# A graph network's message table: the bias added by VectorE on eviction in place of a bias matmul and ScalarE's copy

### What is the reference?

```python
etypes = jnp.argmax(edge_feat, axis=1)
h = node_feat
for _ in range(4):                                    # STEPS
    trans = jnp.einsum('nd,tod->tno', h, W_edge) + b_edge[:, None, :]
    msg = trans[etypes, src]
    a = jax.ops.segment_sum(msg, dst, num_segments=N)
    h = _gru_cell(a, h, W_ih, W_hh, b_ih, b_hh)
...
# second layer: attention over the same edges (segment max, exp, two segment sums)
```

### What does the change do?

In steps 0 to 2 the bias matmul of each table tile is gone. VectorE adds the bias, which already lies in SBUF on all partitions (`be_s`), as it moves the tile from PSUM to the staging buffer; it does so in its program ahead of the remainders. ScalarE no longer evicts the tiles, and its copies of the states now stand ahead of the stores that it issues. The table made before step 0 is left as it was.

```diff
 def next_table(s, u):                       # ScalarE
...
+    act.wait_ge(s_tn, v + 1)
     for t in ts_:
-        i = s * NT + tile_seq[s].index(t)
-        slot = (NT + i) % SLOTS
-        act.wait_ge(s_tb, i + 1)
-        act.wait_ge(s_tw[slot], 16 * ((NT + i) // SLOTS))
-        act.activation(tabst[0:ROWS[t], slot, :], ps[0:ROWS[t], 7 if t == ts_[0] else 5, :], ACT.Copy).then_inc(s_tbe, 1)
+        r, at = ROWS[t], P * (t - ts_[0])
+        last = act.activation(hs[(s + 1) % 2][0:r, t, 0, :], ps[0:r, 6, at:at + P], ACT.Copy)
+    last.then_inc(s_hi, 1)
     for t in ts_:
         i = s * NT + tile_seq[s].index(t)
         slot = (NT + i) % SLOTS
         act.wait_ge(s_tbe, i + 1)
         act.dma_start(tabs[(s + 1) % 2][...], tabst[0:ROWS[t], slot, :]).then_inc(s_tw[slot], 16)
-    act.wait_ge(s_tn, v + 1)
-    for t in ts_:
-        r, at = ROWS[t], P * (t - ts_[0])
-        last = act.activation(hs[(s + 1) % 2][0:r, t, 0, :], ps[0:r, 6, at:at + P], ACT.Copy)
-    last.then_inc(s_hi, 1)
...
 def next_rows(s, u):                        # TensorE
...
-    mm(at, h_t[:, P * t:P * t + ROWS[t]], we_s[:], start=True, stop=False)
-    mm(at, sel[:, 0:ROWS[t]], be3[:], start=False, stop=True).then_inc(s_tb, 1)
+    mm(at, h_t[:, P * t:P * t + ROWS[t]], we_s[:], start=True, stop=True).then_inc(s_tb, 1)
...
 def parts_of(s, u):                         # VectorE, steps 0 to 2
...
+    for t in ts_:
+        i = s * NT + tile_seq[s].index(t)
+        slot = (NT + i) % SLOTS
+        dve.wait_ge(s_tb, i + 1)
+        dve.wait_ge(s_tw[slot], 16 * ((NT + i) // SLOTS))
+        tt(tabst[0:ROWS[t], slot, :], ps[0:ROWS[t], 7 if t == ts_[0] else 5, :], be_s[0:ROWS[t], :], ALU.add).then_inc(s_tbe, 1)
     dve.wait_ge(s_hi, v + 1)
```

### What does the profiler show before the change?

The page is one execution under the profiler, slowest core; times in us unless marked ns, Lnnn a source line. Parts: engine busy times, 40 slices in busy tenths (PEclk is TensorE's granted clock), DMA queues, the critical chain, the costliest instruction groups (busy, mean ns, idle before and its releaser), DMA issues.

```text
span 2320.7 us, 23224 instructions
## 1 busy us (share of the span) xinstructions
PE 1669.7 (72%) x9092; PEld 1128.3 (49%) x9210; DVE 666.2 (29%) x1529; ACT 278.1 (12%) x626; POOL 1515.1 (65%) x1549
## 2 busy tenths in 40 slices
PE   6215229999788999888999888999563565555565
PEld 2215114444565566554566555566452454445554
DVE  7069830000321012121012221012212333433333
ACT  3000000000211011111001111001003111111110
POOL 0766147773663777774777774777763777777772
PEclk9555559999898999888999888989666556566656
DMA  5973214454243655443655444654113222222221
GB/s 192 384 267 112 74 66 137 136 150 138 87 129 118 191 175 169 138 134 117 198 164 174 134 125 132 184 152 123 52 48 78 58 55 57 61 62 55 64 58 32
DMA packets 137073, 288.92 MB, mean 124 GB/s; under 512 B 36374, under 2 KB 77166, under 8 KB 135552
## 3 DMA queue, kind: packets, MB, share of 16 engines
q1 hardware_dynamic: 48288, 146.26, 20.1%
q0 software_dynamic: 49120, 92.36, 15.4%
q10 hardware_dynamic: 39552, 48.76, 5.8%
HBM read 228.64 MB, written 58.62 MB: 124 GB/s over the span
## 4 chain that ended last, share of the span: by engine, by line
POOL 47%; PE 21%; issue 16%; DVE 9%; ACTq 4%; DMA 1%; ACT 1%; another core or an unknown queue 0%; POOLq 0%; DVEq 0%; SPq 0%
POOL wide L764 30%; POOL wide L773 16%; PE ps L1288 8%; ACTq L932 3%; DVE wide L1837 3%; DVE wide L1841 2%; PE ps L1291 2%; PE ps L1352 2%; PE ps L1312 2%; PE ps L1331 1%; PE ps L1016 1%; PE ps L1467 1%; POOL tab_a L745 1%; PE ps L1353 0%; ACT wide L917 0%
## 5 line engine op out<-in xcount | busy, mean ns | idle before, releaser
L1288 PE MATMUL ps<-wide 128*128 128x512 bf16 (+1 forms) x2616 | 652.6, 389 | 64.6 <-DMA wide<-tab_a 41.9
L764 POOL DMA_INDIRECT wide<-tab,idx x502 | 493.1, 982 | 243.1 <-issue 150.9
L764 POOL DMA_INDIRECT wide<-tab0b,idx x502 | 488.6, 973 | 205.4 <-issue 152.4
L773 POOL DMA_INDIRECT wide<-tab_h,src_i x391 | 394.4, 1009 | 155.6 <-issue 118.3
L1312 PE MATMUL ps<-wide 128*128 128x64 f32 (+7 forms) x2288 | 333.8, 308 | 215.9 <-DVE wide L1805 86.4
L1288 PEld LDWEIGHTS ps<-wide 128*128 128x128 bf16 (+1 forms) x2700 | 264.7, 100 | 385.6 <-issue 110.9
L1312 PEld LDWEIGHTS ps<-wide 128*128 128x128 f32 x2288 | 330.3, 227 | 234.0 <-DVE wide L1805 87.5
L745 POOL DMA_INDIRECT tab_a<-wide x140 | 136.3, 973 | 113.7 <-DVE wide L1941 71.3
L1805 DVE TENSOR_TENSOR wide<-iota,rel_s 128x896 f32<-128x896 f32 x72 | 77.8, 1081 | 240.6 <-PE ps L1312 240.6
L1352 PE MATMUL ps<-we_s,h_t 128*128 128x512 f32 (+1 forms) x150 | 98.6, 745 | 58.3 <-DVE h_t L1891 57.8
L1467 PE MATMUL ps<-wide 128*128 128x64 f32 (+7 forms) x866 | 133.5, 324 | 0.0
(11 more groups left out here) (218 smaller groups left out, 1431.3 us busy)
## 6 DMA issues: line engine op xcount, KB each, us to landing
wide<-tab_a SPq DMA_DIRECT2D x180, 640.0 KB, 4.1
tab_a<-zeros ACTq DMA_DIRECT2D x9, 3200.0 KB, 25.7
tab0b<-wide ACTq DMA_DIRECT2D x48, 256.0 KB, 2.5
wide<-tab_k SPq DMA_DIRECT2D x10, 1024.0 KB, 4.8
wide<-tab,idx POOLq DMA_INDIRECT x502
wide<-tab0b,idx POOLq DMA_INDIRECT x502
wide<-tab_h,src_i POOLq DMA_INDIRECT x391, 2.6
tab<-wide SPq DMA_DIRECT2D x24, 256.0 KB, 2.0
```

Of the source, the lines that this page charges most:

```text
L764: pool.indirect_dma_start(g_msg[:, n % RINGS * HALF + k - k0, :], None, tabs[s % 2], bass.IndirectOffsetOnAxis(idx0[:, k:k + 1], 0)).then_ ...
L773: pool.indirect_dma_start(edge[:, slot, :], None, tab_h, bass.IndirectOffsetOnAxis(src_i[:, k:k + 1], 0)).then_inc(s_farr[j % RINGS * 2 + ...
L1288: last = mm(ps[:, bank, :], hs[s % 2][0:rows, c, v, :], ring[0:rows, q % AR, i, :], start=(g == begun_at[x] and v == 0), stop=(g == done_a ...
```

### How long did it take before?

| what | value |
| --- | --- |
| time, median of 3 runs | 2321.47 us (2319.38 to 2323.47) |
| the profiled execution | 2322.57 us, span 2320.7 us |
| busy, whole span | TensorE 1669.7 us, VectorE 666.2, ScalarE 278.1, GpSimd 1515.1 |
| stretch 540 to 727 us (second half of step 0) | 21 of the 75 bias matmuls |
| stretch 727 to 1047 us (gathers of step 1) | GpSimd busy 243.22 us in 250 instructions, and 75.9 us of issue gaps between them |
| stretch 1047 to 1071 us (end of step 1) | 4 bias matmuls, granted TensorE clock 0.93 |
| stretch 1360 to 1413 us (end of step 2) | 8 bias matmuls, granted TensorE clock 0.84 |
| the bias matmul, L1353, x75 | 379/381/634 ns (least/median/most) |
| ScalarE's eviction, L917, x75 | 591/597/598 ns |

### Did it help?

Change in run time: -0.97%.

The change made the kernel faster by more than forecast: 2296.72 us median (2294.54 to 2302.95, 4 runs), beside 2320.51 us for the kernel before in the same session; the ratio is 0.9903, 95% interval 0.9887 to 0.9919. The forecast was 2307 us, its range 2299 to 2317 us; the measured time lies 2.3 us under it. In the kernel after the table matmul is L1346, the transposes L1349, the GRU matmuls L1325 to L1335, the dense sums L1282, the gathered rows' sums L1306, ScalarE's copies L915, VectorE's addition L1904 and the remainders L1909.

The account below looks back on a forecast made before the run. The prediction took TensorE to bound the kernel through the second half of step 0. Its terms were summed to 15 to 16 us, less 1 us for other waits, giving 2307 us, range 2299 to 2317 us.

Parts of the forecast that it names:

- TensorE bounds the second half of step 0: From 540 to 727 us in step 0, GpSimd waits 46.5 us for row matmuls and TensorE 15.0 us for remainders.
- nine waiting units: Units where TensorE waits for the remainders: about 1.1 us saved each with the bias matmuls, 10 us for nine.
- two others: Two further units, beside the nine waiting ones, were to give 0.9 us.
- the wait's saving: Per waiting unit, remainders begin about 1.0 us after the table matmuls end, which gives some 0.5 to 0.75 us.
- 2 to 3 us in the first two units of step 0: First two units of step 0, in a chain through VectorE at a low clock: 2 to 3 us gained.
- in the middle of steps 1 and 2 nothing is won: Middle of steps 1 and 2: gathers leave no room, 243.2 us busy and 75.9 us issue gaps in 320 us.
- the ends of steps 1 and 2: Where the last gathered rows have landed and TensorE closes the chain: about 1.3 and 2.5 us gained.
- later stores: Each step's last store issued some 0.3 us later, after the copies and slower addition: minus 0.9 us in all.
- The sum of the forecast: All terms over the kernel: 15 to 16 us gained, less 1 us for what other waits absorb.
- The way to slower: Additions queue in VectorE's program behind work waiting on TensorE, delaying tiles about 0.1 us, step ends more: 2327 us.

### Why was the prediction right in direction and too small?

**The main cause.** The kernel got faster by 23.8 us (2320.51 to 2296.72 us), nearly all of it in step 0, where TensorE is what the gathers wait for. There a shorter hand-over between the units and 21 matmuls fewer give about 10 us directly, and TensorE, which then stood still for less time, ran at the full clock for more of it, which gives up to 8.8 us more. Two records of each kernel, for the stretch from the third unit's GRU matmuls to the first gather of step 1:

| mean of two records | before | after | difference |
| --- | --- | --- | --- |
| start of the program to the first gather | 57.8 us | 57.0 us | -0.8 |
| first gather to the third unit's GRU matmuls | 514.0 us | 509.7 us | -4.3 |
| the stretch, at full clock | 140.2 us | 130.2 us | -10.0 |
| the stretch, cost of the lower clock | 16.5 us | 7.7 us | -8.8 |
| first gather of step 1 to the end | 1591.9 us | 1592.6 us | +0.7 |

The differences add up to the 23.2 us between the mean spans (2320.35 and 2297.15 us). Single records differ more than the means show: from the first gather of step 1 to the end the kernel after took 1595.9 us in one and 1589.3 us in the other, the kernel before 1592.8 and 1591.1. The two parts of the stretch are worked out: (1 - granted clock) x length is taken as the cost of the clock, the most that it can be, and what is left as the length at full clock.

That the waits cost clock as well as their own length is shown by one run: with six matmuls of no use put into each of eight of these waits, the kernel before took 2310.38 us, by the ratio 0.38% less (0.23 to 0.54%), at an unchanged full-clock length of 140.6 us, with the clock of the stretch at 0.94 in place of 0.89. The places agree: behind waits of some 1.84 us the clock fell to 1.2 GHz four and two times in the two records of the kernel before, and behind the same waits at 1.06 us, or filled, never; what was left of the lower clock in the kernel after came for the greater part behind two or three waits of 3.1 us for the gates' result, which the change left alone. The Trainium skill, "TensorE: Matmul & The Clock Gate", section "What's actually happening", states that the engine is throttled by default and that activity releases it; the run with the waits filled agrees. The same section says that the gate's count runs freely, so that one kernel differs between executions; the two records of the kernel after, 0.97 and 0.92 in the stretch, agree.

**Step: TensorE bounds the second half of step 0, and the hand-over and the bias matmuls are the cost there.** Right, and nearly right in size. Forecast were 10 us for nine waiting units and 0.9 us for two others; measured are 10.0 us of full-clock length (mean of two records). With the new hand-over alone and the matmuls kept, that length fell by 6.4 us and the kernel took 2310.45 us; with the matmuls alone taken away it fell by 4.1 us and the kernel took 2307.47 us. The forecast put the wait's saving at 0.5 to 0.75 us a unit, with the remainders some 1.0 us after the table matmuls, behind transposes and copies; they began 0.72 us after, as addition and copies ended together (at 674.81 and 674.78 us in one unit), and the saving was 0.78 us (1.84 to 1.06 us).

**Step that failed: the durations of TensorE's instructions were held as they were, so the clock was left out of the sum.** The chance to see it was in the profile before: the clock in the stretch was 0.89, and six GRU matmuls after a wait took 2.83 to 2.93 us in three units and 1.56 us in others. In the kernel after, all eight GRU groups that still followed a wait took 1.56 us in one record, and in the other one of the eight took 2.93 us, as the clock had already fallen behind a wait of 3.1 us before it. The forecast named a low clock only for the first two units of step 0 and had no term for it in the second half of step 0; there it measured 8.8 us in the mean of two records, with single executions 7 us apart. Why removing the matmuls alone also raised the clock, with the waits left at 1.84 us, stays open: that kernel's clock was 0.91 and 0.93 in its two records.

**Step: 2 to 3 us in the first two units of step 0, through VectorE's chain.** Right in size. From the first gather to the first scatter of the counts, a stretch in which both units lie on VectorE's chain, it was 257.05 us before (58.02 to 315.07) and 254.67 after (56.65 to 311.32), 2.4 us less; in the second records it was 257.25 and 254.21 us. The other 1.6 us of the 4.3 in the table are not assigned; there the two records of the kernel before differ by 3 us.

**Step: in the middle of steps 1 and 2 nothing is won, as the gathers leave no room.** The steps as wholes agree: they took 343.32 and 342.36 us before, 341.94 and 344.20 us after.

**Step: the ends of steps 1 and 2 give 1.3 and 2.5 us, less 0.3 us a step for later stores.** Wrong, by the same omission of the clock: they gave nothing, +0.7 us from the first gather of step 1 to the end. From a step's last gather to the first of the next, these ends took 22.94 and 22.72 us before; by windows:

```profile
1048.26:1071.20 22.94, 19.90 (x83) 10.53 (x85) 5.83 (x20) 4.78 (x12) 0.00 (x1) 0.93 0.32 101
1390.84:1413.56 22.72, 21.68 (x102) 12.40 (x102) 7.41 (x23) 6.12 (x15) 0.00 (x0) 0.96 0.32 102
```

and 23.11 and 23.44 us after:

```profile
1019.62:1042.73 23.11, 20.98 (x83) 11.49 (x86) 8.27 (x22) 2.39 (x8) 0.00 (x1) 0.85 0.31 100
1363.49:1386.93 23.44, 21.22 (x83) 11.59 (x86) 8.27 (x22) 2.40 (x9) 0.01 (x2) 0.85 0.30 98
```

At full clock that is 21.3 and 21.8 us before, 19.6 and 19.9 us after: 1.7 and 1.9 us were saved, and the lower clock cost 1.9 and 2.6 us more than before. The second records have the same clocks and lengths within 0.2 us. The instructions in order of time at the end of step 1, before:

```profile
1050.12 1.81 PE L1312 MATMUL ps<-wide 128*128 128x64 f32 x12 [2.73 <-DMA wide<-tab0b,idx]
1052.16 1.92 PE L1352 MATMUL ps<-we_s,h_t 128*128 128x512 f32 x2 [0.22 <-issue]
```

and after:

```profile
1021.48 2.78 PE L1306 MATMUL ps<-wide 128*128 128x64 f32 x12 [4.20 <-DMA wide<-tab0b,idx]
1024.47 3.57 PE L1346 MATMUL ps<-we_s,h_t 128*128 128x512 f32 x4 [0.22 <-issue]
```

TensorE waited longer for the last gathered rows, 4.20 in place of 2.73 us, and what followed ran at half clock: twelve row matmuls took 2.78 in place of 1.81 us, and the four passes of the table matmuls 3.57 us, against 1.98 us for the same four at full clock. From the landing to the next gather it took 21.08 us before (1050.12 to 1071.20) and 21.25 after (1021.48 to 1042.73): the clock took back what the hand-over and the matmuls had saved. That the longer wait lowered the clock is not shown: without the bias matmuls the wait was 2.33 us and the clock of this end 0.86, and the kernel before had 0.93 again behind a wait of 3.49 us. The later stores came about, but behind the addition of 0.69 us and not behind the copies: at the end of step 0 the store was issued 0.12 us and the first gather 0.39 us later after the last table matmul than before (3.63 and 4.02 us).

**The sum of the forecast** was added up low: its terms give 15.8 to 16.8 us, not 15 to 16, and 14.5 us were taken. Without the clock's 8.8 us the table has 14.4 us; that this meets the forecast is partly luck, as the 2.9 us forecast for the ends of steps 1 and 2 less the stores did not come, while 0.8 us before the first gather and the unassigned 1.6 us did.

**The way to slower**, additions queued in VectorE's program behind other work, did not come about: VectorE stood idle before each of the 75.

### What carries over to other kernels?

When a change shortens the waits of a TensorE that sets the time, add a term for its clock: take the granted clock of that stretch from the profile, and (1 - clock) x length is the most that can come back; here 17.3 us stood there, more than the direct saving of 10 us, and about half of it came. The reverse was seen at the ends of steps 1 and 2, where TensorE first waits for gathered rows: the clock there was lower after the change and took back the gain, from a cause that is not shown. To compare kernels, take (1 - clock) x length off a stretch first, where TensorE sets its pace: full-clock lengths of the stretch of step 0 repeated within 0.8 us where the stretch itself differed by 8 us. Where the gathers set the pace it is of no use: over step 2 they were 309.8 and 303.6 us in two records of the kernel after, for lengths of 344.20 and 341.09 us.

### What did the runs show of the hardware?

- Six matmuls of no use in each of eight waits made the kernel 8.8 us faster, ratio 0.9962 (0.9946 to 0.9977): the clock that they kept was the gain, as the full-clock length of the stretch stayed at 140.6 us.
- Executions of one and the same kernel differed by 8.1 us in one stretch (133.80 and 141.92 us) through the granted clock, 0.97 and 0.92, while their total times were 2298.47 and 2299.41 us, as the rest of the kernel differed the other way.
- TensorE's granted clock fell to 1.2 GHz right behind waits of some 1.84 us (four and two times in the stretch, in two records of the kernel before), and never right behind the same waits at 1.06 us.
- VectorE's addition out of PSUM took 0.692 us for 128x512 fp32, ScalarE's copy of such a tile 0.597 us.
